# Two graph layers over one adjacency matrix: where the gate weights and x are loaded, when the dense layer runs, and how the accumulators are laid out

## What was changed

The sixteen loads of the gate weights (w_in) go from ScalarE's queue to GpSimd's. x is loaded by quadrants of partitions, two on SyncE's queue and two on ScalarE's, ahead of the group's adjacency and not behind it. The dense layer runs 11 units after a job's last, the ReLU 14. The two pairs of accumulators become one tile of four banks: a first-layer job uses them as before, a second-layer job takes one of four by turns. The high part of two units is written with each unit's 512 values in one piece, where each was 16 strips of 32. The part left out passes the new accessors on, lets a unit be split without being shared (no unit is), moves TensorE's waits for transposed blocks to every second unit, and rewrites the end of the GpSimd function in the same operations.

```diff
@@ constants @@
-DENSE_AT = 6
-RELU_AT = 9
-TAIL = 12
+DENSE_AT = 11
+RELU_AT = 14
+TAIL = 16
@@ tiles @@
-        a_hi = sb("a_hi", [P, NHI, STRIPS, 2 * Q], F32R)
+        a_hi = sb("a_hi", [P, NHI, 2, B], F32R)
...
-        acc = ps("acc", [P, 2, B])
-        acc_z = ps("acc_z", [P, 2, B])
+        sums = ps("sums", [P, 4, B])
...
-            return rows[:, :, unit.at * Q:(unit.at + 2) * Q]
+            return rows[:, :, unit.at * Q:(unit.at + 2) * Q].rearrange("p s (t k) -> p t s k", t=2)
+
+        def high_of(pair):
+            return a_hi[:, pair % NHI].rearrange("p t (s k) -> p t s k", s=STRIPS)
+
+        def acc(j):
+            return sums[:, j % 4 if jobs[j][0] else j % 2, :]
+
+        def acc_z(j):
+            return sums[:, 2 + j % 2, :]
@@ loads of x @@
+        def load_x(queue, g, half):
+            for c in g.cols:
+                for q in (2 * half, 2 * half + 1):
+                    queue.dma_start(x_full[q * Q:(q + 1) * Q, c], x_rows[c // 4, c % 4, q]
+                                    ).then_inc(x_loaded[c], 16)
...
         @block.sync
         def _(sp):
-            def load_x(c):
-                for q in range(4):
-                    sp.dma_start(x_full[q * Q:(q + 1) * Q, c], x_rows[c // 4, c % 4, q]
-                                 ).then_inc(x_loaded[c], 16)
-
             for g in groups:
+                if g.n < NB // 2:
+                    load_x(sp, g, 0)
                 load_half(sp, g, 0)
-                if g.n < NB // 2:
-                    for c in g.cols:
-                        load_x(c)
@@ TensorE, multiply @@
-                dst, start = acc[:, j % 2, :], u == first_unit[j]
-                if start and j >= 2:
+                dst, start = acc(j), u == first_unit[j]
+                if start and 2 <= j < NB + 2:
                     pe.wait_ge(agg_ready, j - 1)
+                if start and NB + 2 <= j < NB + 4:
+                    pe.wait_ge(part_ready, NB - 1)
+                if start and j >= NB + 4:
+                    pe.wait_ge(agg_ready, j - 3)
...
-                hi = a_hi[:, pair % NHI, :, (t % 2) * Q:(t % 2 + 1) * Q]
+                hi = a_hi[:, pair % NHI, t % 2, :]
@@ ScalarE @@
-                nc.scalar.activation(a_hi[:, pair % NHI], pair_of(a_full, unit), ACT.Copy
+                nc.scalar.activation(high_of(pair), pair_of(a_full, unit), ACT.Copy
                                      ).then_inc(hi_done, 1)
...
             for g in groups[:NBUF]:
+                load_x(act, g, 1)
                 load_half(act, g, 1)
             act.dma_start(w0[:, :], w_agg).then_inc(weights_loaded, 16)
...
-            for S in range(NB // 4):
-                for q in range(4):
-                    act.dma_start(w_in[q * Q:(q + 1) * Q, 4 * S:4 * S + 4], w_rows[S, q],
-                                  allow_slow_non_contiguous=True).then_inc(w_loaded, 16)
-            for u in range(NU + TAIL):
+            for u in range(-HI_AHEAD, NU + TAIL):
                 if u in loads_at:
+                    if loads_at[u].n < NB // 2:
+                        load_x(act, loads_at[u], 1)
                     load_half(act, loads_at[u], 1)
@@ GpSimd @@
+            for S in range(NB // 4):
+                for q in range(4):
+                    pool.dma_start(w_in[q * Q:(q + 1) * Q, 4 * S:4 * S + 4], w_rows[S, q],
+                                   allow_slow_non_contiguous=True).then_inc(w_loaded, 16)
             step(g.memset(w1[:, D:D + 1], 0.0))
```

More of the change, by code:

```diff
@@ L49, in __init__ @@
         self.both = not group.second and c < group.r
+        self.split = self.both
 def spread(a, b):
@@ L103, in build @@
     job_ending = {u: j for j, u in ends.items()}
-    split = [unit.u for unit in units if unit.both and unit.t % 2 == 0]
+    split = [unit.u for unit in units if unit.split and unit.t % 2 == 0]
     split_at = {u: k for k, u in enumerate(split)}
@@ L301, in multiply @@
                 j = g.job
-                dst, start = acc[:, j % 2, :], u == first_unit[j]
-                if start and j >= 2:
+                dst, start = acc(j), u == first_unit[j]
+                if start and 2 <= j < NB + 2:
                     pe.wait_ge(agg_ready, j - 1)
-                if not unit.both:
-                    if unit.at == 0 or t == 0:
+                if start and NB + 2 <= j < NB + 4:
+                    pe.wait_ge(part_ready, NB - 1)
+                if start and j >= NB + 4:
+                    pe.wait_ge(agg_ready, j - 3)
+                if t % 2 == 0:
+                    if j == 0:
+                        pe.wait_ge(x_loaded[c], 64)
+                    if g.second:
+                        pe.wait_ge(z_ready, z_order.index(c) + 1 if c < NB - 1 else NB)
+                if not unit.split:
+                    if t % 2 == 0:
                         pe.wait_ge(turned, UT * (g.n + 1))
[L308 to L311, removed]
                     product(dst, x_full[:, c, t, :], unit_of(a_full, unit), start=start
@@ L315, in multiply @@
                 pair = split_at[u - t % 2]
-                hi = a_hi[:, pair % NHI, :, (t % 2) * Q:(t % 2 + 1) * Q]
+                hi = a_hi[:, pair % NHI, t % 2, :]
                 lo = unit_of(a_lo, unit)
-                dst_z, start_z = acc_z[:, j % 2, :], u == first_z[j]
-                if t == 0:
+                if unit.both and t == 0:
                     pe.wait_ge(row_out, c + 1)
@@ L322, in multiply @@
                     pe.wait_ge(hi_done, pair + 1)
[L323 to L328, removed]
+                left_hi, left_lo = (z_hi, z_lo) if g.second else (x_hi, x_lo)
+                product(dst, left_lo[:, c, t, :], hi, start=start)
+                product(dst, left_hi[:, c, t, :], hi)
+                if unit.both:
+                    dst_z, start_z = acc_z(j), u == first_z[j]
+                    if start_z and j >= 3:
+                        pe.wait_ge(part_ready, j - 2)
+                    product(dst_z, z_lo[:, c, t, :], hi, start=start_z)
+                    product(dst_z, z_hi[:, c, t, :], hi)
                 if t % 2 == 0:
                     pe.wait_ge(lo_done, pair + 1)
-                product(dst_z, z_hi[:, c, t, :], lo)
-                product(dst, x_hi[:, c, t, :], lo).then_inc(mul_done, 1)
+                if unit.both:
+                    product(dst_z, z_hi[:, c, t, :], lo)
+                product(dst, left_hi[:, c, t, :], lo).then_inc(mul_done, 1)
             def dense_layer(j):
@@ L368, in aggregate @@
                     act.wait_ge(dense_done, j - 1)
-                nc.scalar.activation(agg[:, j % 2, :], acc[:, j % 2, :], ACT.Copy).then_inc(agg_ready, 1)
+                nc.scalar.activation(agg[:, j % 2, :], acc(j), ACT.Copy).then_inc(agg_ready, 1)
                 if r >= 1:
@@ L372, in aggregate @@
                         act.wait_ge(part_stored[r % 2], 16 * ((r - 1) // 2))
-                    nc.scalar.activation(part[:, r % 2, :], acc_z[:, j % 2, :], ACT.Copy
+                    nc.scalar.activation(part[:, r % 2, :], acc_z(j), ACT.Copy
                                          ).then_inc(part_ready, 1)
@@ L426, in low @@
                 nc.vector.tensor_tensor(pair_of(a_lo, unit), pair_of(a_full, unit),
-                                        a_hi[:, pair % NHI].bitcast(F32), ALU.subtract
+                                        high_of(pair).bitcast(F32), ALU.subtract
                                         ).then_inc(lo_done, 1)
@@ L446, in aggregate @@
                 if r == 0:
-                    nc.vector.tensor_copy(agg[:, j % 2, :], acc[:, j % 2, :]).then_inc(agg_ready, 1)
+                    nc.vector.tensor_copy(agg[:, j % 2, :], acc(j)).then_inc(agg_ready, 1)
                 else:
@@ L450, in aggregate @@
                     dve.wait_ge(part_loaded[k % 2], 16 * (k // 2 + 1))
-                    nc.vector.tensor_tensor(agg[:, j % 2, :], acc[:, j % 2, :], part[:, k % 2, :],
+                    nc.vector.tensor_tensor(agg[:, j % 2, :], acc(j), part[:, k % 2, :],
                                             ALU.add).then_inc(agg_ready, 1)
@@ L529, in row_block0 @@
                 pool.sem_inc(act_read, 1)
[L530 to L535, removed]
                 step(norm(g, step, y[:, :, :], inv_root))
@@ L538, in row_block0 @@
                 step(g.memset(y[:, :, D - 1:D], 1.0))
[L539 to L543, removed]
+                rest = slice(0, UT)
+                if r < NB - 1:
+                    step(g.tensor_tensor(x_hi[:, r, rest], x_full[:, r, rest], wide_zero[:, rest], ALU.add))
+                    step(g.tensor_tensor(x_lo[:, r, rest], x_full[:, r, rest],
+                                         x_hi[:, r, rest].bitcast(F32), ALU.subtract))
+                if r < NB - 1:
+                    step(g.tensor_tensor(z_hi[:, r], y[:, :, :], wide_zero, ALU.add))
+                    step(g.tensor_tensor(z_lo[:, r], y[:, :, :], z_hi[:, r].bitcast(F32), ALU.subtract))
+                else:
```

(2 more changed lines are left out.)

## The computation

```python
def reference(x, adj, L0_gnn_w, L0_gnn_W_agg, L1_gnn_weight):   # x 8192x128, adj 8192x8192, f32
    s = sigmoid(L0_gnn_w)[:, None]
    l0 = s * relu((adj @ x) @ L0_gnn_W_agg) + (1 - s) * x
    x = layernorm(x + l0)
    l1 = relu((adj / adj.sum(axis=1, keepdims=True)) @ (x @ L1_gnn_weight)) + 1e-4
    return layernorm(x + l1)
```

## Baseline

| | |
|---|---|
| time, median of 3 | 1797.8 us (1795.47 to 1798.19) |
| the profiled execution: time, span | 1793.28 us, 1791.2 us |
| TensorE busy | 1677.7 us (94%) |
| VectorE, ScalarE, GpSimd busy | 71%, 17%, 32% |
| HBM | 239 GB/s over the span; 302 GB/s in the fullest of 40 slices |
| granted TensorE clock, mean | 0.98 |
| window 300 to 900 us | TensorE busy 597.10 of 600 us, 234 GB/s |

### Its profile

The page is one execution under the profiler, slowest core; times in us unless marked ns, Lnnn a source line. Parts: engine busy times, 40 slices in busy tenths (PEclk is TensorE's granted clock), DMA queues, the critical chain, the costliest instruction groups (busy, mean ns, idle before and its releaser), DMA issues.

```text
span 1791.2 us, 17027 instructions
## 1 busy us (share of the span) xinstructions
PE 1677.7 (94%) x5312; PEld 988.4 (55%) x5312; DVE 1262.9 (71%) x1085; ACT 301.5 (17%) x401; POOL 575.2 (32%) x906
## 2 busy tenths in 40 slices
PE   5589999999999999999999999999899989999985
PEld 2234455555666677677777777775344444344442
DVE  3466767767877778788787878786667656666664
ACT  0000001111221223223233333331000000000000
POOL 0021331240340422404041423183154364444433
PEclk9799999999999999999999999999999999999998
DMA  9999999989988978978787677778999999999993
GB/s 225 207 271 282 302 266 253 262 236 256 244 238 229 241 216 220 241 190 236 203 214 209 184 201 186 194 188 230 265 262 296 285 278 290 255 291 289 263 292 85
DMA packets 483882, 428.82 MB, mean 239 GB/s; under 512 B 62224, under 2 KB 480912, under 8 KB 483792
## 3 DMA queue, kind: packets, MB, share of 16 engines
q1 hardware_dynamic: 240192, 210.08, 45.2%
q10 hardware_dynamic: 239280, 205.85, 42.9%
q0 software_dynamic: 4320, 11.80, 2.0%
HBM read 419.40 MB, written 8.13 MB: 239 GB/s over the span
## 4 chain that ended last, share of the span: by engine, by line
PE 76%; DMA 11%; ACTq 6%; DVE 2%; issue 2%; SPq 1%; POOL 1%; ACT 0%; POOLq 0%
PE acc L296 56%; PE acc_z L296 19%; DMA a_full<-adj 11%; ACTq L270 4%; PE fin L342 2%; ACTq L399 2%; DVE a_full L421 1%; SPq L270 1%; DVE a_lo L426 1%; DMA x_full<-x 1%; DVE agg L451 0%; SPq L279 0%; POOL sq L235 0%; DMA y_out<-y 0%; ACT act_out L387 0%
## 5 line engine op out<-in xcount | busy, mean ns | idle before, releaser
L421 DVE STREAM_TRANSPOSE a_full<-a_full 128x1024 f32<-128x1024 f32 (+1 forms) x800 | 969.2, 1217 | 456.9 <-DMA a_full<-adj 454.7
L296 PE MATMUL acc<-a_full,x_full 128*128 128x512 f32 x2176 | 963.5, 601 | 68.2 <-DVE a_full L421 32.5
L296 PEld LDWEIGHTS acc<-a_full,x_full 128*128 128x128 f32 x2176 | 415.5, 193 | 579.5 <-issue 510.5
L359 ACT ACTIVATE a_hi<-a_full 128x1024 fp32r<-128x1024 f32 x240 | 248.6, 1058 | 578.9 <-PE acc L296 274.7
L426 DVE TENSOR_TENSOR a_lo<-a_full,a_hi 128x1024 fp32r<-128x1024 f32 x240 | 307.7, 1282 | 50.7 <-ACT a_hi L359 49.2
L524 POOL DMA_DIRECT2D partial<-part x15 | 10.0, 666 | 633.7 <-ACT part L373 633.7
L296 PE MATMUL acc<-a_hi,x_lo 128*128 128x512 f32 x480 | 201.6, 420 | 2.3 <-ACT a_hi L359 2.3
L296 PE MATMUL acc_z<-a_lo,z_hi 128*128 128x512 f32 x480 | 193.7, 404 | 3.4 <-DVE a_lo L426 3.3
L296 PE MATMUL acc<-a_lo,x_hi 128*128 128x512 f32 x480 | 192.4, 401 | 0.0
L296 PE MATMUL acc_z<-a_hi,z_lo 128*128 128x512 f32 x480 | 192.3, 401 | 0.0
L296 PE MATMUL acc_z<-a_hi,z_hi 128*128 128x512 f32 x480 | 192.0, 400 | 0.0
(11 more groups left out here) (59 smaller groups left out, 531.2 us busy)
## 6 DMA issues: line engine op xcount, KB each, us to landing
a_full<-adj SPq DMA_DIRECT2D x1536, 128.0 KB, 5.2
a_full<-adj ACTq DMA_DIRECT2D x1536, 128.0 KB, 6.0
x_full<-x SPq DMA_DIRECT2D x64, 64.0 KB, 7.6
a_full<-adj SPq DMA_DIRECT2D x64, 64.0 KB, 3.9
a_full<-adj ACTq DMA_DIRECT2D x64, 64.0 KB, 4.3
partial<-part POOLq DMA_DIRECT2D x15, 256.0 KB, 5.8
part<-partial POOLq DMA_DIRECT2D x15, 256.0 KB, 6.3
y_out<-y POOLq DMA_DIRECT2D x60, 64.0 KB, 4.9
```

Of the source, the lines that this page charges most:

```text
L296: return nc.tensor.matmul(dst, left, right, start=start, stop=False, skip_group_check=True)
L359: nc.scalar.activation(a_hi[:, pair % NHI], pair_of(a_full, unit), ACT.Copy).then_inc(hi_done, 1)
L421: nc.vector.transpose(place, place).then_inc(turned, 1)
```

## On the chip

New time over old: 0.9712, so faster.

| | before | after |
|---|---|---|
| time, median of 4 | 1796.63 us | 1743.38 us (1740.07 to 1748.32) |
| ratio to before | | 0.9712 (0.9675 to 0.9749) |
| the profiled execution: time, span | 1793.28 us, 1791.2 us | 1748.32 us, 1746.5 us |
| TensorE busy | 1677.7 us (94%) | 1657.3 us (95%) |
| HBM over the span | 239 GB/s | 245 GB/s |

The account below looks back on a forecast made before the run. The prediction took the first job to be bound by its 21 MB of loads and the second layer by late data. From 1797.8 us it took 17 for each, giving about 1763 us, range 1743 to 1784.

Parts of the forecast that it names:

- the two places of the gain: Two stretches where TensorE idles, the start and the second layer; the forecast put 17 us on each.
- the first job: At the start: moving the gate weights to GpSimd's queue and splitting x shortens TensorE's waits, put down as 17 us.
- the rate of 240 to 260 GB/s: First job, bound by its 21 MB: some 85 us, perhaps 98 with the last group's transposes and products, before near 117.
- The remark that the small packets would still load the engines: At the start: the gate weights' small packets still load the DMA engines after the move; no separate size given.
- The high parts in one piece should not matter: Split units' products: no gain, since products with high and low parts start alike and ScalarE and VectorE have slack.
- half of its waits for the aggregate: Second layer: 17 of 34 us won; about half comes back as waits for transposed blocks because data stays late.
- 301 GB/s: Second layer: DMA rate needed with no idle time, up from 275 GB/s; the most that any slice reached.
- The later dense layer delays each row block by five units, well before its use: Dense layer at 11 units: each row block comes five units later, still well before its use; no cost counted.
- The way to a slower kernel: Slow GpSimd issue makes ScalarE hold adjacency loads some 40 us, second layer DMA-bound: about 1810 us; slower had chance 0.05.

## Afterwards

### Why the prediction held, at the edge of its range

The forecast was 1763 us, 1743 to 1784, and the time 1743.4, at the range's lower edge; two of the four executions lie below it. So it held in part by luck: the two places of the gain were right, but the first was put too low, and a third gain, of some 13 us, was put at nothing.

- Main cause: the first job. It was forecast to win 17 us by moving the gate weights off ScalarE's queue and halving x between two queues; it won 26.6 (job 1's first product at 84.4 us, before at 111.0). The mechanism was right. The sixteen gate-weight loads stood in ScalarE's queue ahead of its half of the adjacency, and from 25 to 55 us that queue moved 0.10 MB where it moves 4.76 now, while SyncE's moved 5.56 and now 4.95. What made the loads slow is their 4-byte packets, which the forecast did not say: with the same sixteen loads on ScalarE's queue in runs of 64 bytes the kernel took 1742.8 us, as changed; with the 4-byte packets there 1761.5.
- The term that was too small is the rate of 240 to 260 GB/s for the first job's 21 MB: with both queues at work the engines moved 318 to 327 GB/s from 20 to 80 us. About 5 of the 26.6 us were in no term: before, the granted clock fell to its lower level twice in this job, while TensorE waited, and the same products took 63.2 us of work and not 58.4. The remark that the small packets would still load the engines came true, at a small price: with the loads on GpSimd's queue the first 20 us moved 206 GB/s, with them later on ScalarE's 266, and TensorE's first product came at 18.0 us and not 14.9.
- The split of x, with its place ahead of the adjacency, was needed as much. With x alone back on one queue behind the adjacency the kernel took 1761.9 us, TensorE waiting 34.2 us for x. Either obstacle alone keeps job 1 at about 102 us, so the parts' separate losses must not be added.
- "The high parts in one piece should not matter" was wrong, the largest error in kind. The argument was that products with high and low parts start at the same distance. They did, but both lay in strips, so their likeness said nothing of strips. With the strips alone put back the kernel took 1759.2 us, 15.8 more, and the six products of a unit took 1.43 us and not 1.40. Why TensorE takes longer with strips is not shown.
- The second layer was forecast to win 17 of 34 us, half of its waits for the aggregate (a job's copied-out sum); the two traces give 14.9. The mechanism was right: the aggregate stood on VectorE behind transposes of late data, TensorE went past it, and 33.2 us of waits for transposed blocks now stand where 8.7 stood. That half would come back was not: 24.5 of 34 us did, and the forecast came near since another 4 us were won in shorter dense products, which no term named. Five kernels with the late dense layer and four accumulators took 516 to 527 us from job 16's first product to the last, the kernel before 541.8 in its one trace. Of the two parts the later dense layer is the likelier cause: with it alone undone the second layer took 534.0 us by this count and the kernel 1755.1, though its interval and that of the changed kernel just overlap; with two accumulators the kernel took 1748.2 us, an effect not resolved. The forecast took 301 GB/s, the most that a slice of the kernel before had reached, for a ceiling; it was none, since a slice of the changed kernel's second layer moved 312.
- "The later dense layer delays each row block by five units, well before its use" missed a cost. From job 1's first product to job 16's, five kernels with the late dense layer and high parts in one piece took 1111.9 to 1117.1 us, the one with the dense layer back at six units 1106.8, the one with strips 1127.6, the kernel before 1120.0. That fits the 5.8 us that the first layer won after job 1: about 13 us from the high parts less about 7. Some 4 of these 7 us are waits of TensorE for high and low parts (10.6 us against 6.7 with the dense layer back at six units); the rest is not accounted for. That ScalarE, whose ReLU stands in one order with the high parts, stalls there longer is argued from the order of its work, not shown. At the end VectorE waited 3.9 us for GpSimd to finish the row block before the last, which runs five units later; the end lost 2.6 us, and with the dense layer back at six units it was as short as before, 18.3 us.
- The way to a slower kernel, GpSimd issuing the gate weights so slowly that ScalarE holds its loads, did not come: the sixteen issues took 10.5 us in all.

### What to carry to other kernels

Look at packet counts before queue positions: sixteen loads of 2 KB in 4-byte packets held a queue for some 31 us here, and all adjacency behind them. The sign is one queue with almost no bytes while the other goes on, not the DMA share. When two obstacles both hold one stage, undo each part alone; here putting either one back cost some 18 us of a joint 27. Equal timing of two operands shows that a layout is free only if their layouts differ.

### What the runs showed of the hardware that was not expected

- The same access pattern of 8,192 scattered 4-byte values made 8,448 packets from ScalarE's queue and 512 from GpSimd's. With them put back on ScalarE's queue an issue took 2.28 us in the median, up to 3.5, and 0.65 us on GpSimd in the changed kernel, up to 0.82.
- One of the two queues alone moved 204 GB/s (ScalarE's, 58 to 73 us with the gate weights back on its queue) and 217 GB/s (SyncE's, 29 to 33 us with all of x on it), both together 324 (25 to 55 us in the changed kernel).
- The mean DMA share does not tell the limit: from 25 to 55 us it was 1.15 at 182 GB/s with 4-byte packets, 1.15 at 247 GB/s with all of x on one queue behind the adjacency, 1.13 at 324 GB/s in the changed kernel.
- After a one-pass (f32r) product of 512 columns, of the high part with the second layer's low part, the next one began 240 ns later with the high part in 16 strips of 32 values, 228 in one piece (medians).
